# Moving the second expert bias from a VectorE add into the TensorE accumulation

**Trace summary.** The page is one execution under the profiler, slowest core; times in us unless marked ns, Lnnn a source line. Parts: engine busy times, 40 slices in busy tenths (PEclk is TensorE's granted clock), DMA queues, the critical chain, the costliest instruction groups (busy, mean ns, idle before and its releaser), DMA issues. The chain is left out here.

```text
span 982.1 us, 19624 instructions
## 1 busy us (share of the span) xinstructions
PE 894.3 (91%) x7659; PEld 737.1 (75%) x7659; DVE 727.4 (74%) x1902; ACT 542.1 (55%) x989; POOL 141.7 (14%) x164
## 2 busy tenths in 40 slices
PE   2887999998998899879999948999999999999997
PEld 2776888877887788658999934777777777777776
DVE  3797568487758746957579856778977887788777
ACT  4696344444345322114556438686867777687751
POOL 1100110000000020200213220111221212112122
PEclk9899999999999999989999867999999999999999
DMA  9811312013202105551458546354255335424211
GB/s 214 223 53 49 97 49 74 2 55 92 68 2 75 43 1 180 174 137 27 127 150 223 133 125 160 75 137 98 57 148 119 66 83 160 98 50 97 66 33 49
DMA packets 134827, 95.02 MB, mean 97 GB/s; under 512 B 63579, under 2 KB 129516, under 8 KB 134636
## 3 DMA queue, kind: packets, MB, share of 16 engines
q1 hardware_dynamic: 134734, 93.77, 37.2%
HBM read 54.91 MB, written 29.40 MB: 86 GB/s over the span
## 5 line engine op out<-in xcount | busy, mean ns | idle before, releaser
L1284 PE MATMUL pM<-V,U 128*128 128x264 f16 (+3 forms) x2352 | 291.9, 282 | 0.0
L1284 PEld LDWEIGHTS pM<-V,U 128*128 128x128 f16 x2352 | 229.0, 98 | 43.5
L1792 ACT ACTIVATE gf<-pH,b1c,sc 128x384 f32<-128x384 f32 x192 | 127.8, 669 | 84.7 <-issue 67.5
L2099 PE MATMUL pH<-xT,w1h 128*128 128x384 f16 x768 | 159.5, 331 | 6.3 <-DMA xT<-xs 3.9
L2113 PE MATMUL pY<-w2h,gh 128*128 128x256 f16 x576 | 157.0, 273 | 0.0
L2113 PE MATMUL pY<-w2l,gh 128*128 128x256 f16 x576 | 157.0, 273 | 0.0
L2113 PE MATMUL pY<-w2h,gl 128*128 128x256 f16 x576 | 157.0, 273 | 0.0
L1965 DVE SCALAR_TENSOR_TENSOR gl<-gf,sc,gh 128x384 f16<-128x384 f32 x192 | 112.1, 620 | 50.3 <-ACT gh L1783 50.3
L2099 PEld LDWEIGHTS pH<-xT,w1h 128*128 128x128 f16 x768 | 75.4, 99 | 56.9 <-ACT gf L1792 5.0
L1783 ACT ACTIVATE gh<-gf,sc 128x384 f16<-128x384 f32 x192 | 115.3, 616 | 0.0
L754 ACT CAST V<-pV 128x336 f16<-128x336 f32 x96 | 41.8, 438 | 128.5 <-PE pV L1255 128.5
(11 more groups left out here) (252 smaller groups left out, 1372.1 us busy)
## 6 DMA issues: line engine op xcount, KB each, us to landing
xa<-in_xt SPq DMA_DIRECT2D x16, 576.0 KB, 6.5
xs_scratch<-xs SPq DMA_DIRECT2D x16, 576.0 KB, 3.9
tk<-t_scratch SPq DMA_DIRECT2D x24, 384.0 KB, 3.8
out<-o SPq DMA_DIRECT2D x23, 384.0 KB, 2.9
xs<-in_ew SPq DMA_DIRECT2D x16, 512.0 KB, 4.9
U<-xs_scratch SPq DMA_DIRECT2D x16, 480.0 KB, 4.8
V<-in_w1g SPq DMA_DIRECT2D x6, 784.0 KB, 8.4
w1r<-in_ew SPq DMA_DIRECT2D x8, 512.0 KB, 4.3
```

The lines of the kernel that those rows point to most:

```text
L1284: return nc.tensor.matmul(out[:, :, first:end], U[:, k, hi_u, piece, :], V[:, b % 2, hi_v, k, c, :, first + TILES * d:end + TILES * d], st ...
L1792: nc.scalar.activation(gf[:, (JB * m + j) % GBUFS, :], pH[:, (JB * m + j) % HBUFS, 0:CN], ACT.Gelu, bias=b1c[:, j // FB, j % FB:j % FB + 1 ...
L2099: last = nc.tensor.matmul(pH[:, (JB * m + j) % HBUFS, 0:CN], w[:, k, c, f * P:(f + 1) * P], xT[:, s, x, c, :], start=(i == 0), stop=(i == ...
```

**Old kernel.**

- median of 3 runs: 983.85 us (979.66 to 983.85)
- profiled execution, its own time: 983.85 us
- its span: 982.1 us
- TensorE matmuls busy: 894.3 us (91%)
- VectorE busy: 727.4 us (74%)
- ScalarE busy: 542.1 us (55%)
- GpSimd busy: 141.7 us (14%)
- granted clock from 612 to 971 us: 1.00
- 700 to 760 us: TensorE, VectorE, ScalarE busy: 60.00, 47.24, 46.58 us

**Task.**

```python
t = tokens(x)                                   # (4, 2304, 256)
n = layernorm(t)
w, e = top2(routing(mean(n, axis=1)))           # two experts of eight for each image
h = gelu(einsum('nd,edf->enf', n, W1) + b1)     # 256 -> 512
y = einsum('enf,efd->end', h, W2) + b2          # 512 -> 256
out = t + layernorm(sum_e(w[e] * y[e]) + n) * gamma + beta
```

**Patch.** The weighted sum of b2 is scaled to the units of layer 2's sums and split into float16 parts in one tile `b2z`: the high part in all rows, then the low part over rows 64 to 127. A matmul of a constant tile `b2ones` with `b2z` opens the accumulation of every output tile, so that the bias is there when the 24 products are added. The add on VectorE is gone. Since b2 now shares the scale of layer 2's sums, its magnitude enters the scale: two more units are loaded and reduced in the convolution stage, each half of the b2 of all experts, broadcast to 128 partitions. The GpSimd add of beta waits for the end of the chunk two before, and no longer for the first step of the chunk before.

```diff
@@ -78,8 +78,9 @@
 EXPERTS = 8
-UNITS_1, UNITS = EXPERTS + 1, 2 * EXPERTS + 1
-STAGES, UNITS_SLOT = 3, {2: 2, 3: 3, 4: 3, 5: 3, 6: 4, 7: 2}
+B2_UNITS = 2
+UNITS_1, UNITS = EXPERTS + 1, 2 * EXPERTS + 1 + B2_UNITS
+STAGES, UNITS_SLOT = 3, {2: 2, 3: 3, 4: 3, 5: 3, 6: 4, 7: 2, 8: 2}
 SUMS_AT = 448
...
@@ -546,8 +547,11 @@
             here = stage[u % STAGES]
-            if u == EXPERTS:
-                return eb1.rearrange("e p f -> p e f"), here[:, 0:EXPERTS * 4].rearrange("p (e f) -> p e f", e=EXPERTS)
+            if u in (EXPERTS, UNITS_1 + EXPERTS, UNITS_1 + EXPERTS + 1):
+                if u == EXPERTS:
+                    return eb1.rearrange("e p f -> p e f"), here[:, 0:EXPERTS * 4].rearrange("p (e f) -> p e f", e=EXPERTS)
+                part, h = EXPERTS // B2_UNITS, u - UNITS_1 - EXPERTS
+                return eb2.rearrange("(h e) c -> h (e c)", e=part)[h:h + 1].broadcast_to([P, part * C]), here[:, 0:part * C]
             e, w = (u, ew1) if u < EXPERTS else (u - UNITS_1, ew2)
...
@@ -1524,8 +1528,9 @@
 TOP = 2.0 ** 13
-V1, HB, V2, W1_UP, G_UP, W2_UP, W1_DOWN, Y_DOWN, NSC = range(9)
-SC_STEPS = 10
+V1, HB, V2, W1_UP, G_UP, W2_UP, W1_DOWN, Y_DOWN, B2_UP, NSC = range(10)
+SC_STEPS = 11
+B2_TOP = 2.0 ** 5
 
...
@@ -1714,14 +1721,15 @@
             nc.gpsimd.memset(mhalf[:, :], -0.5).then_inc(c_set, 1)
-            pool.wait_ge(c_set, 2)
+            nc.gpsimd.memset(b2ones[:, :], 2.0 * B2_TOP / P).then_inc(c_set, 1)
+            pool.wait_ge(c_set, 3)
 
             def add_beta(b, m):
 
                 n, s = CHUNKS * b + m, m % 2
                 pool.wait_ge(tk_loaded[m % TBUFS], 48 * (CHUNKS // TBUFS * b + m // TBUFS + 1))
-                if not (is_first(b) and m == 0):
-                    pool.wait_ge(z_step, (n - 1) * Z_ALL + 1)
+                if not (is_first(b) and m < 2):
+                    pool.wait_ge(z_step, (n - 1) * Z_ALL)
                 nc.gpsimd.tensor_tensor(tb[:, s], tk[:, m % TBUFS], bet[:, None, :].broadcast_to([P, CT, C]),
...
@@ -1875,6 +1883,9 @@
                 s.did(tt(scale_of(Y_DOWN), scale_of(V2), scale_of(HB), ALU.mult))
+                s.settle()
+                s.did(nc.vector.tensor_scalar(scale_of(B2_UP), scale_of(W2_UP), scale_of(G_UP), 1.0 / B2_TOP,
+                                              ALU.mult, ALU.mult))
                 s.at(SC_STEPS)
...
@@ -1939,13 +1950,15 @@
 
-            def add_b2(b, m):
-
-                n = CHUNKS * b + m
+            def split_b2(b):
+
+                s = Steps(dve, b2_step, b, 2)
                 dve.wait_ge(bias_step, 3 * (b + 1))
-                dve.wait_ge(xl_ready, n + 1)
-                tt(tnk[:, m % NBUFS], tnk[:, m % NBUFS], b2c[:, 1, None, :].broadcast_to([P, CT, C]),
-                   ALU.add).then_inc(b2_added, 1)
+                after(dve, y_ready, CT * CHUNKS * b)
+                s.did(nc.vector.tensor_scalar(b2z[:, :], b2c[:, 1, :], scale_of(B2_UP), None, ALU.mult))
+                s.settle()
+                low = slice(P // 2, P)
+                s.did(stt(b2z[low, :], b2c[low, 1, :], scale_of(B2_UP)[low], b2z[low, :], ALU.mult, ALU.subtract))
 
...
@@ -1970,7 +1983,6 @@
                 s.settle()
-                dve.wait_ge(b2_added, n + 1)
 
...
@@ -2043,13 +2054,14 @@
             split_w2(0, high=True)
-            add_b2(0, 0)
+            split_b2(0)
 
             def body(b):
                 for m in range(CHUNKS):
 
                     if m == 0 and not is_first(b):
                         split_w2(b)
+                        split_b2(b)
                     if later(b, m, 1, CHUNKS):
...
@@ -2060,8 +2072,6 @@
                         take_x(*later(b, m, XAHEAD, CHUNKS))
-                    if later(b, m, 1, CHUNKS):
-                        add_b2(*later(b, m, 1, CHUNKS))
                     if m == CHUNKS - 2 and later(b, m, 2, CHUNKS):
...
@@ -2105,14 +2115,16 @@
                     pe.wait_ge(w2_step, 2 * (b + 1))
+                    pe.wait_ge(b2_step, 2 * (b + 1))
                 for t in range(CT):
                     if not (is_first(b) and m == 0):
                         pe.wait_ge(z_step, (n - 1) * Z_ALL + (1, 2, 4)[t])
                     terms = [(j, g, w) for j in range(JB) for g, w in ((gh, w2h), (gh, w2l), (gl, w2h))]
+                    nc.tensor.matmul(pY[:, t, 0:C], b2ones[:, :], b2z[:, :], start=True, stop=False)
                     for i, (j, g, w) in enumerate(terms):
                         last = nc.tensor.matmul(pY[:, t, 0:C], g[:, s, j, t * P:(t + 1) * P],
                                                 w[:, j // FB, j % FB, :],
-                                                start=(i == 0), stop=(i == len(terms) - 1))
+                                                start=False, stop=(i == len(terms) - 1))
                     last.then_inc(y_ready, 1)
```

More of the change, by code:

```diff
@@ L1566, in ffn_phase @@
         tb = sb("tb", [P, 2, CT, C], F32)
+        b2z = sb("b2z", [P, C], F16)
+        b2ones = sb("b2ones", [P, P], F16)
         xs2 = sb("xs2", [P, 2, 2, CC, CT, P], F16)
@@ L1611, in ffn_phase @@
         sc_step = sem("sc_step")
-        b2_added = sem("b2_added")
+        b2_step = sem("b2_step")
         y_ready = sem("y_ready3")
@@ L2074, in _ @@
         def _(pe):
-            pe.wait_ge(c_set, 2)
+            pe.wait_ge(c_set, 3)
             for c in range(CC):
```

**After the run.** The kernel now needs 1.2% more time.

| | before | after |
|---|---|---|
| median of the comparison | 981.83 us (4 runs, 979.66 to 983.85) | 991.91 us (4 runs, 989.10 to 996.58) |
| ratio | | 1.0117 (1.0092 to 1.0143) |
| profiled execution, its own time | 983.85 us | 998.17 us |
| its span | 982.1 us | 996.4 us |
| TensorE matmuls busy | 894.3 us | 905.5 us |

The change costs 10.1 us by the medians and 1.2% by the ratio. The profiled execution of the changed kernel is 6.3 us above its median, so its total is not to be compared with the profiled one of before. Its parts are. Fifteen other executions of the changed kernel, on record beside these, have a median of 993.53 us (990.65 to 997.08), and one more took 5237.03 us, which nothing on record explains.

A forecast was written before the change was run, and what follows sets the result against it. The prediction took TensorE to bound the kernel where the change acts. It summed 983.85 us before, 7.5 us for bias matmuls and 0.3 us for two reductions to 991.6 us, range 987.0 to 995.0 us.

The forecast's parts named there:

- 69 bias matmuls: Expert stage, layer 2: one extra matmul per output tile, 0.109 us each, 69 of 72 on the path, 7.5 us.
- TensorE is the bound of the expert stage: Layers 1 and 2 follow without a gap from 613.88 to 967.07 us, at a granted clock of 1.00.
- The adds taken off VectorE give nothing: Expert stage: 24 adds of b2, 22.8 us of VectorE, lie outside TensorE's chain; VectorE idles in every chunk; gain nothing.
- The last chunk's three bias matmuls lie off the path: End of expert stage: these three run while VectorE still finishes the chunk before, so they add nothing.
- The split row: Two small VectorE operations, first where an add stood, in later images within a layer 1 of 7.8 us; cost nothing.
- The two extra units: Convolution stage: two more reductions of 1.22 us make VectorE later by 2.4 us plus a transfer wait; cost 0.3 us.
- 4.42 us of idle time of VectorE: Convolution stage: VectorE idle time following within 12 us of the two reductions, the ground for putting only 0.3 us there.

**Why the prediction was right, and where it was off.**

The prediction was 991.6 us, slower: 983.85 us for the kernel before, 7.5 us for 69 bias matmuls and 0.3 us for two more reductions. Measured were 991.91 us, slower by 10.1 us where 7.8 us had been forecast. That the total came so near is luck. The run of before that it started from, 983.85 us, lay 2 us above the median of the comparison, and two terms were together some 2 us too small. Against the larger samples, 983.5 us before and 993.5 us after, it was 1.9 us too low.

**The main cause: TensorE is the bound of the expert stage, and the change gives it more to do.** This step was right. Layer 1 and layer 2 follow each other without a gap at a granted clock of 1.00, the 2.4 GHz level, and a bias matmul of 128x256 opens each of the 72 tiles at 0.11 us. A chunk, one layer 1 and one layer 2, went from 15.66 to 15.99 us. From the first to the last product of layer 2 it is 368.1 us in the changed kernel and 360.4 us with the bias matmuls alone taken out of it; before the change it was 360.7 us. Where the prediction had 7.5 us, the traces show 7.4 to 7.7 us. The times agree in their coarser way: without the bias matmuls the changed kernel took 985.1 us instead of 991.9 us.

A matmul of 256 columns cost 0.109 us here whether it carried a full product or a constant times the split row. In the Trainium skill, TensorE: Matmul & The Clock Gate, section "Wait — 56ns, not 53.3ns?", a warm matmul takes N / 2.4 GHz plus about 2.5 ns from start to start, an estimate of 109.2 ns for 256 columns; this trace agrees, with 7.86 us for 72 and 2.62 us for 24.

**The adds taken off VectorE give nothing.** This was right too. 24 adds of 951 ns went, 22.8 us, and nothing in the chain of TensorE became shorter. The stronger proof came by accident: the changed kernel's low halves take 148 instead of 112 us on VectorE, since the GpSimd add of beta now starts beside them. With the old wait put back they take 112 us again, while the stretch from the first to the last product of layer 2 stays as it was, 368.2 and 368.1 us. Some 36 us of VectorE's busy time are worth nothing in either direction there. In time the kernel with the old wait took 991.4 us against 991.9 us; by the ratios to their own comparisons it is some 3 us less, within the spread.

**The last chunk's three bias matmuls lie off the path.** The traces bear this out. From the start of the last product of layer 2 of a high by a high half to the end of the program it is 6.9 to 7.0 us in the three profiled kernels with bias matmuls, and 7.2 to 7.3 us in four without them (7.7 us in the kernel before). The last products come 0.33 us later for these three, and the end follows them some 0.3 us sooner.

**The split row was put at nothing, and cost up to 0.8 us.** This step failed in part. The prediction reasoned that its two small operations stand on VectorE where an add stood before. But that add was read by VectorE alone, later, and the split row is what TensorE's first layer 2 waits for. VectorE makes it behind the low halves of the weights, in 0.35 + 0.48 us. TensorE waited 1.16 us for it in the changed kernel, 1.08 us with the old wait of the GpSimd add put back, and only 0.30 us, for the weights, in the kernel before with the two units alone. In all three the layer 1 ahead ran at a granted clock of 1.00 and took 5.05 us. In the kernel before it ran at 0.75 and took 6.43 us, so that TensorE came late and waited for nothing. That hides the cost in a plain comparison: from the first routing matmul to the first product of layer 2 it was 613.7 - 578.4 = 35.3 us before and 621.3 - 586.0 = 35.3 us after, but 34.2 us with the units alone. In which share of the timed runs the clock hides it is not known. A smaller term was not in the prediction at all: the first routing matmul also waits until GpSimd has set the new constant tile, 1.91 us in the four kernels that have it and 1.76 to 1.77 us in the four that do not.

**The two extra units were mis-sized.** The prediction put 0.3 us on them, since 4.42 us of idle time of VectorE follow. That step failed. The idle time was not slack; it was the echo of the wait itself. TensorE stood idle for 6.32 us until VectorE read a bank; only then could TensorE, ScalarE and, last, VectorE go on. What stands on VectorE ahead of that read delays all three, and the idle time moves along with them: it is 3.25 to 4.42 us in all eight profiled kernels, with no, two or six reductions ahead. TensorE's wait is 6.32, 5.55 and 4.99 us in the three without reductions ahead of it and 8.50, 8.08, 7.55 and 6.96 us in the four with the two, on the mean 2.2 us more. The units alone, put into the kernel before, made it 985.4 us (ratio 1.0023, at the edge of the spread). With their reductions tripled, 4.9 us more on VectorE, the wait was 11.88 us and the ratio 1.0069. With the same two reductions two steps later, behind the read that TensorE waits for, the wait was 4.99 us and the ratio 0.9994. So the term is about 2 us, near 2 x 1.2 us, and it is the place that costs.

**What stays open.** The terms are 7.5 us, about 2 us, up to 0.8 us and 0.15 us, together 9.7 to 10.5 us, and the medians differ by 10.1 us. The interval of the ratio, 1.0092 to 1.0143 of 981.83 us, is 9.0 to 14.0 us, so the times do not rule out some 4 us more. The changed kernel without the units took 991.8 us, +8.3 us over its own comparison; that fits 7.5 us but does not by itself show the 2 us. The profiled execution of the changed kernel lost some 5 us more than the 2 us of the units in the convolution stage, whose end (the first routing matmul) came at 586.0 us against 578.4 us. Part of it went with the clock: from 470 to 530 us the mean granted clock was 0.89 there and 0.97 before. But three other kernels with the same units in the same place (alone, without the bias matmuls, with the old wait of the GpSimd add) ended that stage at 581.3, 576.6 and 578.7 us in their profiled executions, so this is the spread of single executions and not a cost of the change.

**What to carry to other kernels.**

Where one engine runs without a gap, work moved to it is paid in full and work taken off another engine is worth nothing: 0.11 us of matmul for each tile outweighed 0.95 us of VectorE for each chunk. Idle time of an engine is slack only if no one waited for what came before it; look at what the other engines waited for at that moment, and where a side task has to go in, put it at a step where the bound engine runs on. A side task of 2.4 us cost about 2 us at one place and nothing that could be measured two steps later. An operation that takes the place of another is free only if no other engine waits for its result: 0.83 us of VectorE where an add of 0.95 us had stood cost TensorE up to 0.8 us. When a constant joins a scale or a check, count the loads and reductions that it brings into an earlier stage.

**What the runs showed that I had not expected.**

- Starting the GpSimd add beside VectorE's low halves raised their mean from 620 to 808 ns, and the add's own from 1824 to 2047 ns. With the add back behind the first step of the chunk before, beside operations that read PSUM and one SBUF tensor, the means were 621 and 1809 ns. The Trainium skill, GPSIMD Engine Reference, section "1. Specifications", names contention on the SBUF interfaces that GpSimd shares with VectorE when a VectorE instruction has two SBUF inputs; these runs agree, since the low half reads `gf` and `gh`, both in SBUF.
- The mean granted clock of the convolution stage differs between executions although its instructions are the same but for the units: 0.97, 0.89, 0.97, 0.91, 0.97 and 0.91 from 470 to 530 us in six profiled kernels (before, the whole change, without units, units alone, without the bias matmul, GpSimd add put back). The stage ended between 576.6 and 586.0 us. The kernel before itself spread from 978.68 to 988.59 us in 27 runs, and the time goes with the mean granted clock of the run, 0.975 in the shortest and 0.962 in the longest (correlation -0.92). A straight line with one slope through the runs of all kernels (an estimate) puts them at a clock of 0.966 at 984.2 us before, 993.6 us after, 991.7 us without the units, 986.8 us with the units alone, 985.5 us without the bias matmuls and 992.7 us with the old wait of the GpSimd add, each to about 0.5 to 0.9 us. This is a sharper reading of the same runs: 8.1 us for the bias matmuls, 1.9 to 2.6 us for the units, and 0.9 us, within its error, for the GpSimd add.
